# Attention and mixture-of-experts layer: order of a slot, sizes of the weight chunks, and when rows of x and converted weights are moved

**Profile.** One profiled execution on the slowest core, in us unless ns is written; L12 is line 12 of the kernel. 1 busy time (PEld: TensorE's weight loads), 2 busy tenths in 40 slices (PEclk: granted clock), 3 DMA queues, 4 the chain that ended last, 5 costly groups with the idle time before them and its releaser, 6 DMA issues.

```text
span 2363.4 us, 56263 instructions; the slowest of 8 cores (2309.1 to 2363.4 us)
## 1 busy us (share of the span) xinstructions
PE 2094.9 (89%) x20570; PEld 1308.0 (55%) x20570; DVE 1030.6 (44%) x1147; ACT 1131.9 (48%) x2582; POOL 814.1 (34%) x715
## 2 busy tenths in 40 slices
PE   2678789898998989976889899999999999999997
PEld 1332344444444444542467676776767767677775
DVE  4118978787888788821122122222222222122220
ACT  4345678888888887760123232332333333233332
POOL 3020000000111101010156565665666666566651
PEclk9879899999999998988999999999999999999999
DMA  8999999999999999997749576382672935729411
GB/s 252 147 152 127 118 115 120 113 121 110 123 111 121 111 111 110 110 183 260 243 65 202 137 158 183 65 258 47 104 237 40 255 75 99 237 28 232 114 20 28
DMA packets 129028, 321.51 MB, mean 136 GB/s; under 512 B 67849, under 2 KB 68857, under 8 KB 122626
## 3 DMA queue, kind: packets, MB, share of 16 engines
q0 software_dynamic: 113856, 271.43, 68.0%
q1 hardware_dynamic: 14914, 46.50, 6.8%
HBM read 1063.98 MB, written 134.48 MB: 507 GB/s over the span
## 4 chain that ended last, share of the span: by engine, by line
PE 74%; DMA 12%; issue 6%; ACT 4%; DVE 3%; SPq 1%; POOL 0%; DVEq 0%; ACTq 0%; POOLq 0%; another core or an unknown queue 0%
PE pg L559 22%; PE pg L573 21%; PE pg L401 11%; DMA wpair<-ws,nidx 6%; PE pg L379 6%; PE pg L412 5%; PE pg L368 5%; DMA xring<-x 4%; ACT prob L650 2%; PE pg L522 2%; DMA xin<-x 2%; PE pg L333 1%; DVE mqparts L974 1%; ACT q L619 1%; PE pg L536 1%
## 5 line engine op out<-in xcount | busy, mean ns | idle before, releaser
L674 ACT ACTIVATE hb<-pg,b1k 128x128 bf16<-128x128 f32 x1248 | 379.9, 365 | 804.2 <-PE pg L559 657.5
L974 DVE TENSOR_REDUCE mqparts<-pg 128x2 f32<-128x1024 f32 x512 | 615.5, 1222 | 130.4 <-PE pg L381 115.5
L650 ACT ACTIVATE prob<-pg 128x512 bf16<-128x512 f32 x1024 | 570.9, 595 | 167.1 <-PE pg L412 104.0
L559 PEld LDWEIGHTS pg<-xT,wpair 128*128 128x128 bf16 x7488 | 465.4, 99 | 155.5 <-issue 48.5
L559 PE MATMUL pg<-xT,wpair 128*128 128x128 bf16 x7488 | 507.1, 221 | 36.3 <-DMA wpair<-ws,nidx 20.9
L573 PE MATMUL pg<-wpair,hb 128*128 128x512 bf16 x1872 | 488.2, 384 | 5.2 <-issue 5.0
L401 PE MATMUL pg<-q,k 128*128 128x512 bf16 (+1 forms) x1024 | 394.9, 393 | 51.9 <-ACT prob L650 39.8
L1138 POOL DMA_INDIRECT wnext<-w,nidx x304 | 345.6, 1137 | 239.4 <-PE pg L573 143.6
L1143 POOL DMA_INDIRECT wpair<-ws,nidx x234 | 239.8, 1025 | 284.3 <-issue 144.2
L1076 DVE TENSOR_SCALAR yo<-pg,wslot 128x1024 f32<-128x1024 f32 x39 | 50.1, 1284 | 635.6 <-PE pg L573 495.8
L412 PEld LDWEIGHTS pg<-v_sb,prob 128*128 128x128 bf16 x4096 | 235.6, 100 | 124.1 <-issue 38.3
(11 more groups left out here) (146 smaller groups left out, 1145.6 us busy)
## 6 DMA issues: line engine op xcount, KB each, us to landing
ws<-wp POOLq DMA_DIRECT2D x24, 4096.0 KB, 267.4
xring<-x SPq DMA_DIRECT2D x16, 512.0 KB, 10.6
stg<-wqk SPq DMA_DIRECT2D x16, 512.0 KB, 16.1
xin<-x SPq DMA_DIRECT2D x16, 512.0 KB, 5.0
y<-x1o SPq DMA_DIRECT2D x16, 512.0 KB, 3.1
wnext<-w,nidx POOLq DMA_INDIRECT x304
stg<-wv SPq DMA_DIRECT2D x8, 512.0 KB, 10.0
xn<-xntok SPq DMA_DIRECT2D x16, 256.0 KB, 24.7
```

The source lines that it names most:

```text
L559: ins = e.matmul(f1[s % NF1][:, f * BT:(f + 1) * BT], chunk(b, c)[:, f * 1024 + dt * 128:f * 1024 + (dt + 1) * 128], xT[b % 2][:, dt * 128 ...
L650: e.activation(prob[u % NPR][:, :], half(2, u % 2), AF.Exp, bias=0.0, scale=1.0 / 8.0).then_inc(sm["exp"])
L674: e.activation(hb[s % NHB][:, f * BT:(f + 1) * BT], f1[s % NF1][:, f * BT:(f + 1) * BT], AF.Gelu, bias=b1k[:, 2 * s + f:2 * s + f + 1], sc ...
L974: e.reduce_max(parts[:, :, qt, kn], pg[n % 2][:, :].rearrange("p (h c) -> p h c", h=2), AX.X).then_inc(sm["red"])
```

**Timings so far.**

- time before, median of 3 runs: 2375.56 us (2372.91 to 2384.18)
- the profiled execution: its own time: 2364.98 us
- its slowest core's span (core 3): 2363.4 us
- busy: PE, DVE, ACT, POOL: 89%, 44%, 48%, 34%
- DMA share in the slices from 59 to 1005 us: 0.9 or more
- granted clock, mean, eight cores: 0.954 to 0.968
- TensorE starts the Q/K products at: about 166 us
- projection, tiles 0 to 3 / tiles 4 to 15: 1059.4 to 1108 us / 1108 to 1159.4 us
- blocks of the experts: 1161.4 to 2352.7 us

**Task.**

```python
xn = layernorm(x)                                   # per token, eps 1e-5
# attention, 16 heads of 64
qkv = xn @ qkv_w.T + qkv_b
attn = softmax(q @ k.T / 8) @ v
a = attn @ proj_w.T + proj_b
# experts: 8 experts, the best 2 of each token, hidden size 4096
gate_logits = xn @ gate_w + gate_b
topk_vals, topk_idx = top_k(gate_logits, 2)
comb = one_hot(topk_idx) weighted by softmax(topk_vals)
h = gelu(xn @ w1[e] + b1[e])                        # exact gelu
y = sum_e comb[e] * (h @ w2[e] + b2[e])
out = x + a + y
```

**Change tried.** Eight things are changed together.

1. In a slot `s1` is issued ahead of `av`.
2. Five chunks are staged (0 to 4). The other 11 are converted in four groups of 3, 2, 3 and 3 chunks, in 22 pieces of the same size; a group is fetched by one DMA, after 8, 11, 14 and 16 of the chunks of the block before.
3. Block 1's `wnext` is filled by VectorE from `wck`, and all blocks use one index list (five routing steps on VectorE fewer).
4. `xin` has four buffers; the first four rows tiles are loaded late in the attention, the others when a tile of the projection has been added.
5. The first conversions wait for 10 normalized tiles, where they waited for 6.
6. At the end of the attention GpSimd fetches staged chunk 4 and groups 0 and 1 (6 MB in bfloat16), where it fetched four pairs (8 MB); groups 2 and 3 follow at the end of the projection.
7. The token rows of the first blocks (`xl`) have three buffers, not four, elsewhere in memory, and are fetched after that.
8. The staged fetches are issued after other counts of finished chunks (`nexts`).

```diff
@@ -26,8 +26,12 @@
-NALT = 4
-NPAIR = (NCK - NALT) // 2
+NALT = 5
+GROUP = ((5, 3), (8, 2), (10, 3), (13, 3))
+NGROUP = 4
+CONVERT = [(g, k) for g, (_, n) in enumerate(GROUP) for k in range(2 * n)]
+NXI = 4
 NCV0 = 6
...
@@ -159,20 +163,21 @@
     projbf = at("projbf", [128, 8192], BF16, 65 * K)
-    xin = [at(f"xin{i}", [128, 1024], F32, 97 * K + i * 4 * K) for i in range(2)]
+    xin = [at(f"xin{i}", [128, 1024], F32, 97 * K + i * 4 * K) for i in range(NXI)]
     x1o = [at(f"x1o{i}", [128, 1024], F32, 172 * K + i * 4 * K) for i in range(2)]
...
     wck = [at(f"wck{c}", [128, 4096], BF16, 8 * c * K) for c in range(NALT)]
-    wnext = [at(f"wnext{c}", [128, 4096], BF16, (140 + 8 * c) * K) for c in range(NALT)]
-    wpair = [at(f"wpair{i}", [128, 8192], BF16, (113, 81, 32, 48, 65, 97)[i] * K) for i in range(NPAIR)]
+    wnext = [at(f"wnext{c}", [128, 4096], BF16, (140, 148, 156, 164, 180)[c] * K) for c in range(NALT)]
+    wgrp = [at(f"wgrp{i}", [128, 4096 * n], BF16, (40, 113, 65, 89)[i] * K) for i, (_, n) in enumerate(GROUP)]
...
             return wck[c]
-        return wpair[(c - NALT) // 2][:, (c - NALT) % 2 * 4096:((c - NALT) % 2 + 1) * 4096]
-    xl = [at(f"xl{i}", [128, 1024], BF16, 180 * K + i * 2 * K) for i in range(4)]
+        g = max(i for i in range(NGROUP) if GROUP[i][0] <= c)
+        return wgrp[g][:, (c - GROUP[g][0]) * 4096:(c - GROUP[g][0] + 1) * 4096]
+    xl = [at(f"xl{i}", [128, 1024], BF16, 133 * K + i * 2 * K) for i in range(3)]
     hb = [at(f"hb{i}", [128, 2 * BT], BF16, 188 * K + i * 512) for i in range(NHB)]
...
@@ -299,21 +304,23 @@
+        def load_xin(tt):
+            e.dma_start(xin[tt % NXI][:, :], d_x[tt * 128:(tt + 1) * 128, :]).then_inc(s_xin[tt % NXI], 16)
+        e.wait_ge(sm["s1_mm"], 64 * 6)
+        e.wait_ge(sm["s2_mm"], 128 * 6)
+        for tt in range(NXI):
+            load_xin(tt)
         e.wait_ge(sm["rowc"], 4)
...
         for tt in range(NT):
-            if tt >= 2:
-                e.wait_ge(sm["pj_ev"], tt - 1)
-            e.dma_start(xin[tt % 2][:, :], d_x[tt * 128:(tt + 1) * 128, :]).then_inc(s_xin[tt % 2], 16)
-            if tt >= 1:
-                e.wait_ge(sm["pj_ev"], tt)
-                e.dma_start(d_y[(tt - 1) * 128:tt * 128, :], x1o[(tt - 1) % 2][:, :]
-                            ).then_inc(s_x1[(tt - 1) % 2], 16)
-        e.wait_ge(sm["pj_ev"], NT)
-        e.dma_start(d_y[(NT - 1) * 128:NT * 128, :], x1o[(NT - 1) % 2][:, :]
-                    ).then_inc(s_x1[(NT - 1) % 2], 16)
+            e.wait_ge(sm["pj_ev"], tt + 1)
+            e.dma_start(d_y[tt * 128:(tt + 1) * 128, :], x1o[tt % 2][:, :]).then_inc(s_x1[tt % 2], 16)
+            if tt + NXI < NT:
+                load_xin(tt + NXI)
...
@@ -448,10 +455,10 @@
             s2(u)
+            if s1_step(u) is not None:
+                s1(s1_step(u))
             for a in av_units(u):
                 av(a)
-            if s1_step(u) is not None:
-                s1(s1_step(u))
             q = u // 128 + 2
...
@@ -550,8 +557,8 @@
                     e.wait_ge(sm["cp"], NALT * (b - 1) + c + 1)
-                elif (c - NALT) % 2 == 0:
-                    e.wait_ge(s_wp[(c - NALT) // 2], 16 * (b + 1))
+                elif c in (5, 8, 10, 13):
+                    e.wait_ge(s_wg[(5, 8, 10, 13).index(c)], 16 * (b + 1))
                 if s >= NF1:
...
@@ -795,27 +802,21 @@
-        for first, idx in ((1, nidx), (2, nidx2)):
...
+        done(e.tensor_copy(nidx[:, :], rbe[:, 0:NB]))
...
@@ -1046,12 +1047,12 @@
             e.wait_ge(sm["pj_mm"], tt + 1)
-            e.wait_ge(s_xin[tt % 2], 16 * (tt // 2 + 1))
+            e.wait_ge(s_xin[tt % NXI], 16 * (tt // NXI + 1))
+            if tt == 0:
+                e.wait_ge(sm["rowd"], 32)
             if tt >= 2:
                 e.wait_ge(s_x1[tt % 2], 16 * (tt // 2))
-            if tt == 0:
-                e.wait_ge(sm["rowd"], 32)
-            e.tensor_tensor(x1o[tt % 2][:, :], pg[1 + tt % 2][:, :], xin[tt % 2][:, :], ALU.add
+            e.tensor_tensor(x1o[tt % 2][:, :], pg[1 + tt % 2][:, :], xin[tt % NXI][:, :], ALU.add
                             ).then_inc(sm["pj_ev"])
...
@@ -1059,6 +1060,10 @@
         spread_block(0)
+        for c in range(NALT):
+            e.wait_ge(s_w[c], 32)
+            e.tensor_copy(wnext[c][:, :], wck[c][:, :]).then_inc(sm["dup"])
         spread_block(1)
...
@@ -1088,7 +1093,7 @@
-            p, k = divmod(i, 4)
+            p, k = CONVERT[i]
             e.dma_start(d_ws[p][:, k * 2048:(k + 1) * 2048], d_wp[p][:, k * 2048:(k + 1) * 2048]
...
@@ -1106,7 +1111,7 @@
             if i == 1:
-                e.wait_ge(sm["xn"], 6)
+                e.wait_ge(sm["xn"], 10)
...
@@ -1136,21 +1141,21 @@
             e.indirect_dma_start(wnext[c][:, k * 2048:(k + 1) * 2048], None, d_we[c][k],
-                                 bass.IndirectOffsetOnAxis(ap=nidx2[:, b:b + 1], axis=0),
+                                 bass.IndirectOffsetOnAxis(ap=nidx[:, b:b + 1], axis=0),
                                  bounds_check=last, oob_is_err=False).then_inc(s_wnext[c], 16)
-        def fetch_pair(b, p):
-            e.indirect_dma_start(wpair[p][:, :], None, d_ws[p],
+        def fetch_group(b, p):
+            e.indirect_dma_start(wgrp[p][:, :], None, d_ws[p],
                                  bass.IndirectOffsetOnAxis(ap=nidx[:, b:b + 1], axis=0),
-                                 bounds_check=last, oob_is_err=False).then_inc(s_wp[p], 16)
+                                 bounds_check=last, oob_is_err=False).then_inc(s_wg[p], 16)
...
         def load_block(b):
-            if b >= 4:
-                e.wait_ge(sm["xt_tr"], b - 3)
-            e.indirect_dma_start(xl[b % 4][:, :], None, d_xn,
+            if b >= 3:
+                e.wait_ge(sm["xt_tr"], b - 2)
+            e.indirect_dma_start(xl[b % 3][:, :], None, d_xn,
                                  bass.IndirectOffsetOnAxis(ap=tid[:, b:b + 1], axis=0)
-                                 ).then_inc(s_xl[b % 4], 16)
+                                 ).then_inc(s_xl[b % 3], 16)
...
@@ -1164,30 +1169,36 @@
         e.wait_ge(sm["qk_mm"], 64)
-        for c in range(NALT):
+        for c in range(4):
             e.wait_ge(sm["exp"], 800 + 16 * c)
...
         e.wait_ge(sm["cast"], N_END)
+        e.wait_ge(sm["s2_mm"], NU)
+        e.wait_ge(sm["av_mm"], NU)
+        fetch_first(4)
+        e.wait_ge(s_cv[0], 96)
+        fetch_group(0, 0)
+        e.wait_ge(s_cv[1], 64)
+        fetch_group(0, 1)
+        e.wait_ge(sm["at_tr"], 16)
         for b in range(3):
             load_block(b)
-        e.wait_ge(sm["s2_mm"], NU)
-        e.wait_ge(sm["av_mm"], NU)
-        for p in range(NPAIR - 2):
-            e.wait_ge(s_cv[p], 64)
-            fetch_pair(0, p)
         e.wait_ge(sm["pj_mm"], NT)
-        e.wait_ge(s_cv[NPAIR - 2], 64)
-        fetch_pair(0, NPAIR - 2)
+        e.wait_ge(s_cv[2], 96)
+        fetch_group(0, 2)
         e.wait_ge(sm["pj_ev"], NT)
-        e.wait_ge(s_cv[NPAIR - 1], 64)
-        fetch_pair(0, NPAIR - 1)
+        e.wait_ge(s_cv[3], 96)
+        fetch_group(0, 3)
         for c in range(NALT):
+            e.wait_ge(sm["dup"], c + 1)
             for k in range(2):
...
-        nexts = {2: (0, 0), 3: (0, 1), 4: (1, 0), 5: (1, 1), 7: (2, 0), 9: (2, 1), 11: (3, 0), 13: (3, 1)}
+        nexts = {2: (0, 0), 3: (0, 1), 4: (1, 0), 5: (1, 1), 6: (2, 0), 7: (2, 1), 9: (3, 0), 10: (3, 1),
+                 12: (4, 0), 13: (4, 1)}
+        groups = {8: 0, 11: 1, 14: 2, 16: 3}
         for b in range(1, NB):
...
@@ -1196,14 +1207,13 @@
                         fetch_next(b + 1, c, k)
+                elif done in groups:
+                    fetch_group(b, groups[done])
                 elif done == 1:
...
                         load_block(b + 2)
-                elif done == 15:
-                    if b >= 2:
-                        add_block(b - 2)
-                else:
-                    fetch_pair(b, (done - NALT - 2) // 2)
+                elif b >= 2:
+                    add_block(b - 2)
         add_block(NB - 2)
```

More of the change, by code:

```diff
@@ L60, in build_program @@
              for k in range(2)] for c in range(NALT)]
-    d_wp = [nc.dram_tensor(f"wp_{i}", [E * 128, 8192], F32, kind="ExternalInput").ap() for i in range(NPAIR)]
+    d_wp = [nc.dram_tensor(f"wp_{i}", [E * 128, 4096 * n], F32, kind="ExternalInput").ap()
+            for i, (_, n) in enumerate(GROUP)]
     d_b2 = nc.dram_tensor("b2", [8, 1024], F32, kind="ExternalInput").ap()
@@ L73, in build_program @@
     d_xn = nc.dram_tensor("xn", [S + 128, DM], BF16).ap()
-    d_ws = [nc.dram_tensor(f"ws{i}", [E * 128, 8192], BF16).ap() for i in range(NPAIR)]
+    d_ws = [nc.dram_tensor(f"ws{i}", [E * 128, 4096 * n], BF16).ap() for i, (_, n) in enumerate(GROUP)]
     sb = nc.alloc_sbuf_tensor
@@ L101, in build_program @@
     nidx = sb("nidx", [128, NB], mybir.dt.uint32)
-    nidx2 = sb("nidx2", [128, NB], mybir.dt.uint32)
     K = 1024
@@ L194, in build_program @@
```

(36 more changed lines are left out.)

**After the run.** The kernel now needs 1.2% less time.

| | before | after |
|---|---|---|
| time, median (runs) | 2379.45 us (4) | 2350.51 us (4) |
| range | 2372.91 to 2384.18 us | 2346.53 to 2384.76 us |
| ratio | | 0.9875, 95% interval 0.9835 to 0.9914 |
| the profiled execution: its own time | 2364.98 us | 2346.53 us |
| its slowest core's span | 2363.4 us (core 3) | 2344.9 us (core 0) |

The change makes the kernel 1.25% faster, by 28.9 us between the medians (2379.45 - 2350.51). The 2384.76 us of the changed kernel is a disturbed run in which one die fell behind; the ratio leaves it out.

The account below looks back on a forecast made before the run. The prediction took DMA to bound three stretches (start, projection, expert changes) and TensorE the rest. Its terms, 20 + 15 + 3 - 10 = 28 us less, gave 2347 us, range 2318 to 2372 us.

Parts of the forecast that it names:

- Start, gate at 10 tiles instead of 6: Kernel start: tiles 10 to 13 load ahead of the conversions, one slow round of x loads is left; 20 us less.
- The conversions end earlier, not later: Weight conversions: they start later, but with 22 pieces for 24 they end earlier; no us of its own.
- Projection: Projection's first tiles: four x tiles lie ready, stores still queue behind 6 MB; half of 32 us excess won, 15 us.
- Slot order: Attention slots: changes when VectorE gets scores, not how often scores come for exp; 0 to 3 us, nothing put down.
- Expert changes: Seven expert changes: less data, but first fetch later and last need earlier; about 2 us more each, 10 us lost.
- Block 1's staging: Block 1 of the experts: its missing staged fetch is off TensorE's path; 3 us less.
- The rival to "slower": Expert changes: groups and staged float32 collide, 7 times 6 us; start's slow round merely moves; 2385 us; slower 0.06.

**Why the prediction was right or wrong.**

The time was forecast at 2347 us and measured at 2350.5 us. That the total agrees so closely is luck: two misses cancel, a gain of 15 us in the attention that was put at nothing, and a loss at the expert changes that was put at 10 us and is 25 us.

The main cause of the measured gain is that fewer pieces of weights are converted, 22 instead of 24, so that the conversions end well before the projection and what is won ahead of it is kept: 23.7 us from the gate and about 15 us from the slot order. The conversions keep the DMA engines full (share 0.95 and more in windows of 10 us), and each piece takes 41 us; the last one landed at 1032 us before and at 980 us after, with the projection starting at 1063 and 1024 us. In none of the three kernels with 24 pieces did the experts begin earlier than about 1160 us, whatever was won ahead of it. Before, it was 1160.7 us. In the kernel before with the slot order alone changed, the last piece landed at 1037 us, the attention was 21.8 us shorter, the projection 19.9 us longer, the experts began at 1158.9 us, and the whole was 0.999 of before. In the changed kernel with four staged chunks and 24 pieces, the last piece landed at 1059 us, 33 us into the projection; start and attention were 24 and 12 us shorter, the projection took 137 instead of 98 us, the experts began at 1164.1 us, and the whole was 1.0115 of before. With 22 pieces all kernels begin the experts at 1099 to 1126 us. No kernel had fewer pieces and nothing else changed; the four staged chunks come closest.

Step by step:

- Start, gate at 10 tiles instead of 6: forecast 20 us, measured 23.7 us less until the Q/K products, and with the gate alone put back 23.4 us more there, of which 16 us were left when the experts began. Right in size and mechanism: one slow round of loads of x is left (27.1 us) of two (34.5 and 35.1 us). The loads of x wait because they share the DMA engines with the conversions. The Trainium skill, in "DMA: Bandwidth & Descriptors", section "Queues, rings and completion order", says that each DMA engine takes turns between the queues it has work for, a packet at a time; the trace agrees in so far as these loads of 512 KB, issued behind conversions that take 293 us in the median from issue to landing, land after 27 to 35 us; they are slowed (the median of all 16 loads is about 10 us), but do not wait for the conversions ahead of them.
- "The conversions end earlier, not later": right, by 52 us (1032 against 980 us), and far more important than the prediction made it, which gave it no term of its own. In windows of 10 us of core 0 the DMA share first falls below 0.8 at 1050 us before and at 1010 us after, although the first conversion starts at 76 us instead of 48 us.
- Projection, 15 us from rows of x that lie ready and from 6 MB of fetches instead of 8: measured 11.8 us, but the reason was wrong for the rows. With two buffers and late loads the projection took 87.2 us instead of 86.0, so the ready rows are worth 1 us. With 6 MB of fetches but 24 conversion pieces it took 137.1 us, so the smaller fetch does not free it by itself; the earlier end of the conversions is needed. How much of the 11.8 us is the 6 MB was not tried. The stores of y that were to hold the third tile landed in 3.3 us in the median on core 0; what TensorE still stood for there was 10.5 us, until two constant rows (`b2x`) had landed.
- Slot order, "when VectorE gets its scores, not how often scores come for exp", nothing put down: this step failed. With the order put back the attention took 13.5 us more; with the order alone changed in the kernel before, 21.8 us less. The prediction looked only at the wait for exp, and on core 3 that one is unchanged when the order is put back (31.2 against 33.3 us). TensorE's Q/K products waited for VectorE's copy into q, 18.9 us with the old order and 9.6 us with the new, and that copy comes at the end of a batch of scores that now arrive earlier. With the order alone changed in the kernel before, this wait fell from 19.7 to 10.5 us on core 0, and the wait for exp fell too, by 3.3 us on core 0 and 12.3 us on core 2. The rest of the gain has no row of its own.
- Expert changes, 2 us more for each of 7 and 10 us in all: direction right, term too small. It did not follow from its own working either, as 7 x 2 us is 14 us. The mean block with a change grew by 3.2 us, from 34.3 to 37.5 us, and the stretch by 25.1 us (17 to 22 us in three other kernels with the same expert code). The 11 MB took 41.0 us and the 12 MB 44.3 us, as forecast (3.5 us less), and the window between first fetch and last need is three chunks shorter (5.3 us), as forecast (5.5 us). Together they give 2.0 us of the 3.2 us. TensorE's waits for these transfers grew by 10 to 26 us from core to core, 16.6 us in the mean or 2.4 us for each change, which is near those 2 us; the other 0.8 us of each change is no wait for them. Groups that are fetched one chunk earlier gave 0.9 to 1.4 us per change back, and 12 MB in 20 chunks cost 1.0 to 1.3 us more, which fits the window and not the fifth staged chunk. TensorE now stands twice at most changes (37 of 57 places with such waits), and between the two stops it works at a granted clock of 0.64 in the window shown, but this is not the missing part: with groups of 2, 2, 2, 2 and 3 chunks it stood twice at 8 of 58 only, and the blocks with a change were no shorter than the longer window alone gives. What the rest is stays open.
- Block 1's staging, 3 us: the time from the end of block 0 to the end of block 1 fell from 36.3 to 28.6 us on core 0 and from 34.9 to 29.6 us on core 3, and rose from 27.5 to 28.6 us on core 5. It is 4 to 8 us on the four cores of one die and none on the other four. Block 0 became 7 to 11 us longer on those same four cores, so the two may belong together. That the missing 8 MB of fetches did it fits the trace; no kernel ran with that part alone.

The rival to "slower" named a collision of 10 MB of staged float32 with the groups. At the change shown, on core 0, the DMA share is 0.74 in the 6 us in which the first group is issued, so the staged fetches were about done by then, and the kernel with four staged chunks had blocks with a change that were no shorter (38.4 us). So no collision shows.

**What to carry to other kernels.**

A background transfer that fills the DMA engines for most of a kernel is a second critical path: note when it ends, and compare that with the first stage that needs the engines. In the kernels here, time won on the compute engines ahead of that point was lost again unless the background work ended earlier too; and a change that seems worthless alone (the slot order, 0.999) kept about 15 us once it did.

A fetch that is not done when its user arrives is sized by its window: bytes over rate against the chunks between the first issue and the last need. Fewer and larger groups shorten that window at both ends.

When one accumulator bank is shared between products and a slower engine's results, look at the waits for that engine too, and not only at the longest line.

**What the runs showed of the hardware that I had not expected.**

Block 0 of the experts took 40 to 43 us on all cores before. After the change it takes 48 to 52 us on the four cores of one die and 31 to 33 us on the other four. The five kernels with this expert code or a variant of it that ran on the other two chips show the same split, all with the other die as the long one (40 to 57 us against 32 to 37 us), and the slowest core of each profile is on the long one. Whether the chip or the kernel decides which die it is, these runs do not show. On core 0 the table of waits has 7.5 us in 12 waits for nothing that the profile shows, and clocks of 0.66 to 0.87 in four of the five windows of 10 us in question, while DMA is idle from 1140 us on (share 0.02 to 0.04). On core 5 of the same execution the clock is 1.00 from 1110 to 1140 us. I have no cause for it, and no kernel tried it.

The float32-to-bfloat16 conversions move 102 to 116 GB/s as the profile counts it with all 16 engines full (core 0 before, 900 to 1020 us), where the windows with bfloat16 fetches at a change have 264 to 408 GB/s. A piece takes 41 us; its 4.19 MB of destination over 41 us is those 102 GB/s, so the profile counts the bytes written and not the 8 MB read. At 280 GB/s 4.19 MB of bfloat16 would take 15 us.
